# Attention and router kernel: a reciprocal, a group of transposes and a scatter change their places

## The chip, the cores and the metric

The kernel runs on one core of a Trainium2 chip. The metric is the device time of one execution in microseconds (us); less is better. A core has five engines with an instruction stream each, which meet only at semaphores: TensorE (PE: matmuls and transposes), VectorE (DVE), ScalarE (ACT), GpSimd (POOL) and SyncE (SP, which here issues transfers).

## What is computed

The input is 32 batches of 128 tokens with 256 features. Each batch attends causally with 16 heads of 16 features (queries from the normed `x`, keys and values from a context), then every token goes through one of 14 experts, chosen by a router. The reference, cut to its core:

```python
x = x + tanh(g_xattn[0]) * attention(layernorm(x), ctx, ctx, wq, wk, wv, dense)   # softmax(q k^T / 4 + causal mask) v
h = layernorm(x)
logits = h @ router_w                       # 14 experts
assignments = argmax(logits); weight = softmax(logits)[assignments]
x = x + tanh(g_ffn[0]) * weight * (gelu(h @ w1[e] + b1[e]) @ w2[e] + b2[e])   # e = assignments
```

## The kernel before

It has two stages. Stage one (up to about 330 us of the profile) does attention and routing, a batch in each step of a software pipeline that is written out by hand for each engine. Stage two goes through 45 slots of 128 tokens sorted by expert; the change doesn't touch it.

Each engine runs a function `step(t)` for t = 0 to 40. `t.back(k)` is the batch k steps back, so in one step an engine works on several batches at different points: scores, softmax and their transposes are those of batch b = t-3, attention's output and the residual those of c = t-4, the router's logits those of e = t-7, the rank of a token among its expert's those of f = t-8. The router works on pairs: in even steps from t = 8 DVE has a chain of small operations for e (L767 to L780, "the e chain"), in odd steps from t = 9 one for f (L740 to L761, "the f chain"). Steps 0 to 11 and 32 to 40 are written out, and steps 12 to 31 are a loop of four steps a turn. On each engine the order is that of the code; nothing is scheduled by a program.

The path of one step of stage one, with the names used below:

- PE computes the **scores** of b into banks 0 to 3 (L887, L892), after the keys have been masked (POOL, `mask_keys`, L427) and banks 0 to 3 are free.
- DVE takes the maxima of a bank's four heads (L652, `maxima(0)` to `maxima(3)`), and ACT the 16 exponentials with their row sums (L538), four for each q.
- PE transposes the exponentials of each q (L900). I call the four groups **T0, T1, T2, T3**; T0 and T2 go to bank 4, T1 and T3 to bank 5. DVE copies T0 and T1 out (L660), ACT copies T2 and T3 (L546). T3 may start only when DVE has copied T1.
- Between them PE has the projections of queries and keys (L878), the dense layer of c (L976, after DVE's L688) and the values of the next batch (L987).
- The **reciprocal** of the row sums (DVE L735, needs all 16 exponentials) goes to POOL, which spreads it over 256 columns (L441, `rinv_rep`). PE transposes that in the next step (**L951**, needs `rinv_rep_ready`), then attends with the probabilities (L908). Behind L951 all further work of that PE step is queued. DVE copies L951's output out (L678), between `maxima(0)` and `maxima(1)`.
- At the step's end DVE has the statistics of two layer norms (L785, L788, L792, L796), and then the next step's `maxima(0)`.
- POOL has L441, two inverse deviations (L412 and L414, twice), the biased residual (L466), in even steps from t = 10 two casts and the scatters of two batches' token names (L418, an indirect DMA of its own queue), and the key mask.

Of the kernel before, what the change touches and what calls it, by code (L numbers as in the profile page):

```python
# [112 lines left out]
def flamingo_kernel(nc, x, ctxt, gates, wq, wk, wv, wd, bqk, bv, bd, rw, w1b, w2, consts, out):  # L113
# [5 lines left out]
    with ExitStack() as ctx:  # L119
# [261 lines left out]
        @block.gpsimd  # L381
        def _(pool):
            done = [0]

            def link(ins):

                done[0] += 1
                ins.then_inc(setup_pool, 1)
                pool.wait_ge(setup_pool, done[0])

            pool.memset(half[:, :], -0.5)
            pool.memset(values, 0.0)
            pool.memset(seen[:, :], 0.0)
            pool.memset(ones_bf[:, :], 1.0)

            link(pool.memset(rows[:, 3, :], 0.0))
            pool.dma_start(token_rows[TOK:TOK + P, :], rows[:, 3, :]).then_inc(idle_written, 16)
            no_names = k_masked.rearrange("p r c v s -> p (r c v s)").bitcast(I32)[:, 0:NAMES // P * 2]
            link(pool.memset(no_names, NO_TOKEN))
            blank = token_names.rearrange("(p n) o -> p (n o)", p=P)  # L400
            for r in range(4):
                n = slice(r * NAMES // P // 2, (r + 1) * NAMES // P // 2)
                pool.dma_start(blank[:, n], no_names[:, n]).then_inc(name_stored[r], 16)
            def hold(sem_, value):

                wait(pool, sem_, value)
                if not isinstance(value, int):
                    pool.sem_inc(pool_waits, 1)

            def inverse_std(b, var, rs, counter, done_):  # L410

                pool.tensor_scalar(rs[:, b.slot, 0:1], var, EPS, None, ALU.add).then_inc(counter, 1)  # L412
                hold(counter, b.n + 1)
                pool.tensor_tensor(rs[:, b.slot, 1:2], rs[:, b.slot, 0:1], half[:, :], ALU.pow).then_inc(done_, 1)  # L414

            def scatter_name(b):

                pool.indirect_dma_start(  # L418
                    out=token_names, out_offset=bass.IndirectOffsetOnAxis(ap=pos[:, b.slot:b.slot + 1], axis=0),
                    in_=name[:, b.slot, :], in_offset=None).then_inc(name_stored[b.slot], 16)  # L420

            def mask_keys(n):

                hold(k_ready, n.n + 1)
                hold(scores_ready, n.n - 1)
                for ch in range(DC):
                    ins = pool.tensor_tensor(  # L427
                        k_masked[:, n.par, ch, :, :],
                        k_t[:, ch, :].rearrange("p (o s) -> p o s", o=1).to_broadcast([P, HT, P]),
                        const("headmask").rearrange("p (v o) -> p v o", o=1).to_broadcast([P, HT, P]),  # L430
                        ALU.mult)
                ins.then_inc(k_masked_ready, 1)

            def step(t):
                a1, a2, c, h, g = t.back(1), t.back(2), t.back(4), t.back(5), t.back(9)
                if c.ok():

                    hold(rinv_ready, c.n + 1)
                    hold(mixed_done, t.n - 4)
                    for gr in range(DC):  # L440
                        ins = pool.tensor_copy(  # L441
                            rinv_rep[:, gr * P:(gr + 1) * P].rearrange("p (j e w) -> p j e w", j=HQ, e=HT),
                            rinv[:, gr * HG:(gr + 1) * HG].rearrange("p (e j o) -> p j e o", j=HQ, o=1)
                            .to_broadcast([P, HQ, HT, DH]))
                    ins.then_inc(rinv_rep_ready, 1)
                if h.ok():

                    hold(moments2_ready, h.n + 1)
                    inverse_std(h, moments2[:, h.slot, 1:2], rstd2, rstd2_step, rstd2_ready)
                if a1.ok():  # L450

                    hold(moments_ready, a1.n + 1)
                    inverse_std(a1, moments[:, a1.slot, 1:2], rstd, rstd_step, rstd_ready)
                first = a2.static and a2.n == 0
                if first:
                    pool.wait_ge(idle_written, 16)
                    for r in range(4):
                        pool.wait_ge(name_stored[r], 16)
                    pool.wait_ge(consts_loaded, 16)
                    mask_keys(a2)  # L460
                    pool.wait_ge(resid_bias_ready, 1)
                if a2.ok():

                    hold(x_loaded[a2.slot], (a2.round + 1) * 16)
                    hold(x2_ready, a2.n - 3)
                    pool.tensor_tensor(x_biased[:, a2.slot, :], x_in[:, a2.slot, :], resid_bias,  # L466
                                       ALU.add).then_inc(x_used, 1)
                if g.ok() and g.par == 1:

                    for b in (g.back(1), g):  # L470
                        hold(name_stored[b.slot], b.round * 16 + 16)
                        pool.tensor_copy(name[:, b.slot, 0:1],
                                         const("token")[:, bass.ds(b.n, 1)]).then_inc(token_written, 1)
                    hold(token_written, g.n + 1)
                    hold(pos_ready, g.n + 1)
                    hold(weight_ready, g.n + 1)
                    scatter_name(g.back(1))
                if a2.ok() and not first:
                    mask_keys(a2)
                if g.ok() and g.par == 1:  # L480
                    scatter_name(g)

            run_steps(pool, step)


            for r in range(4):
                hold(row_stored[r], 16 * (B // 4))
            hold(tables_ready, 1)

            def fetch(r, s, rnd):  # L490

                hold(names_loaded[r], rnd * 16 + 16)
                pool.tensor_copy(fetch_idx[:, r:r + 1], slot_names[:, bass.ds(s, 1), 0]).then_inc(fetch_named, 1)
                hold(fetch_named, s + 1)
                pool.indirect_dma_start(  # L495
                    out=g_rows[:, r, :], out_offset=None, in_=token_rows,
                    in_offset=bass.IndirectOffsetOnAxis(ap=fetch_idx[:, r:r + 1], axis=0)
                ).then_inc(rows_fetched[r], 16)

            def store(r, s):  # L500

                hold(idx_ready, s + 1)
                hold(out_ready, s + 1)
                pool.indirect_dma_start(  # L504
                    out=out_rows, out_offset=bass.IndirectOffsetOnAxis(ap=g_name[:, r, 0:1], axis=0),
                    in_=g_out[:, r, :], in_offset=None, bounds_check=TOK - 1, oob_is_err=False
                ).then_inc(out_stored[r], 16)

            for k in range(R):
                fetch(k, k, 0)  # L510
            with pool.Fori(0, SLOTS // R - 1) as i:
                for k in range(R):
                    hold(base_ready, i * R + (k + 1))
                    fetch(k, i * R + (k + R), i + 1)
                    store(k, i * R + k)
            for k in range(R):
                store(k, SLOTS - R + k)
            for k in range(R):
                pool.wait_ge(out_stored[k], 16 * (SLOTS // R))
# [108 lines left out]
        def _(dve):  # L628
# [18 lines left out]
            def step(t):  # L647
# [82 lines left out]
                                      ALU.add).then_inc(x2_ready, 1)  # L730
                if b.ok():
                    transposed_probs(1)
                    dve.wait_ge(probs_ready, b.n * 4 + 4)
                    wait(dve, rinv_rep_ready, b.n)
                    dve.reciprocal(rinv[:, :], rsum[:, b.par, :]).then_inc(rinv_ready, 1)  # L735
                if f.ok() and f.par == 1:
                    base = (f.n - 1) * 4

# [50 lines left out]
                if c.ok():  # L789
                    dve.wait_ge(stats2_done, c.n + 1)  # L790
                    dve.sem_inc(vector_waits, 1)
                    dve.bn_aggr(moments2[:, c.slot, :], stats2[:, c.slot, :]).then_inc(moments2_ready, 1)  # L792
                if a.ok():
                    dve.wait_ge(stats_done, a.n + 1)
                    dve.sem_inc(vector_waits, 1)
# [72 lines left out]
        def _(pe):  # L868

            def step(t):  # L870
# [99 lines left out]
                if c.ok():  # L970
# [5 lines left out]
                        ins = pe.matmul(bank[7][:, D:2 * D], attn_t[:, ch * P:(ch + 1) * P], wd_sb[:, ch, :],  # L976
                                        start=(ch == 0), stop=(ch == DC - 1))
                    ins.then_inc(dense_done, 1)
                if b.ok():
                    wait(pe, mixed_ready, t.n - 3)  # L980
                    transpose_probs(1)
                if a.ok():

                    if a.static and a.n == 0:
# [3 lines left out]
                                        start=(ch == 0), stop=(ch == DC - 1))  # L988
                    ins.then_inc(v_done, 1)
                if b.ok():  # L990
                    pe.wait_ge(probs_t_vector, b.n * 2 + 1)
                    transpose_probs(2)
                if a1.ok() or h.ok():
# [134 lines left out]
```

## Time and profile before

| | |
|---|---|
| time, median of 3 runs | 533.33 us (532.53 to 534.54) |
| time of the profiled execution | 533.33 us |
| its span in the profile | 531.4 us |
| stage one, up to the last work on the router's table | about 330 us |
| PE busy over the span | 90% |
| DVE, ACT, POOL busy over the span | 62%, 61%, 51% |
| idle on DVE before the reciprocal, 32 times | 26.5 us |

The difference of 1.9 us between span and time lies around the span. A time in the rows is a start in us from the span's beginning, followed by a duration. The end of a matmul is modelled in such a trace, so for PE the starts are the better measure. A bracket at a row's end gives the engine's idle time ahead of it and what released it.

### The profile page before, as it was taken

The numbers are of one execution on the slowest core, as the hardware profiler recorded it, in microseconds if no ns is written. First come the engines' busy times: TensorE is split into PE (matmuls) and PEld (weight loads), VectorE is DVE, ScalarE is ACT, GpSimd is POOL, SyncE is SP. The second block draws the span as 40 slices with busy tenths as digits, with TensorE's granted clock in tenths as the row PEclk, the third lists the DMA queues.
The fourth block names the chain that finished last, engine by engine and source line by source line (L and its number), as shares of the span: only waits on it lengthen the run. The fifth ranks groups of instructions, "written<-read, shape, count | busy, mean of one in ns | idle before, by whom it ended". The sixth has DMA issues, their size and how long they took to land.

```text
span 531.4 us, 16942 instructions
## 1 busy us (share of the span) xinstructions
PE 478.5 (90%) x4893; PEld 414.7 (78%) x4894; DVE 331.9 (62%) x1046; ACT 324.7 (61%) x1459; POOL 272.4 (51%) x502
## 2 busy tenths in 40 slices
PE   2799999999999999999999973199999999999991
PEld 2578888888888888788888853089999999999880
DVE  1568798988888888888889866024343433434330
ACT  1589899898889889798898960033334243334320
POOL 5343536456456555645655434336555655555621
PEclk9999999999999999999999986589999999999997
DMA  7154564122121111212110101499889888887800
GB/s 248 45 182 134 168 192 146 48 57 65 51 69 50 66 43 50 69 49 69 40 59 20 43 21 41 90 339 292 259 269 290 280 267 271 289 262 235 297 2 1
DMA packets 37333, 72.65 MB, mean 137 GB/s; under 512 B 12585, under 2 KB 20911, under 8 KB 37296
## 3 DMA queue, kind: packets, MB, share of 16 engines
q10 hardware_dynamic: 7056, 29.72, 17.6%
q1 hardware_dynamic: 23184, 25.68, 15.8%
q0 software_dynamic: 7056, 16.79, 9.4%
q8 instruction: 19, 0.31, 0.2%
q14 instruction: 18, 0.15, 0.1%
HBM read 58.79 MB, written 15.07 MB: 139 GB/s over the span
## 4 chain that ended last, share of the span: by engine, by line
PE 44%; ACT 27%; DVE 11%; issue 9%; DMA 5%; POOL 2%; SPq 1%; DVEq 1%; ACTq 0%; another core or an unknown queue 0%; POOLq 0%
ACT arena L538 25%; PE bank L1047 14%; PE bank L1057 14%; PE bank L900 3%; DVE negmax L652 3%; PE bank L878 2%; PE bank L892 2%; DMA arena<-token_rows,arena 2%; PE bank L1034 2%; DMA arena<-x 2%; PE bank L976 1%; ACT arena L568 1%; DVE stats L785 1%; PE bank L908 1%; PE bank L987 1%
## 5 line engine op out<-in xcount | busy, mean ns | idle before, releaser
L538 ACT ACTIVATE arena<-bank,negmax 128x128 f32<-128x128 f32 x512 | 182.4, 405 | 40.3 <-DVE negmax L652 40.3
L538 ACT ACTIVATION_READ_ACCUMULATOR arena<-bank,negmax 128x1 f32 x512 | 124.8, 244 | 0.0
L608 ACT ACTIVATE arena<-bank,w_ring 128x128 f32<-128x128 f32 x180 | 51.5, 369 | 84.9 <-issue 44.6
L1047 PE MATMUL bank<-arena,w_ring 128*128 128x128 f32 x720 | 89.5, 278 | 0.6 <-issue 0.6
L652 DVE TENSOR_REDUCE negmax<-bank 128x4 f32<-128x512 f32 x128 | 84.1, 679 | 6.1 <-PE bank L892 4.6
L1057 PE MATMUL bank<-W,arena 128*128 x360 | 85.9, 382 | 1.2 <-DVE arena L847 1.0
L1047 PEld LDWEIGHTS bank<-arena,w_ring 128*128 128x128 f32 x720 | 85.6, 195 | 1.0 <-issue 1.0
L900 PE MATMUL bank<-C,arena 128*128 128x128 f32 x512 | 79.9, 280 | 5.5 <-ACT arena L538 4.0
L847 DVE SCALAR_TENSOR_TENSOR arena<-bank,arena 128x256 f32<-128x256 f32 x45 | 21.8, 484 | 100.2 <-PE bank L1057 87.0
L427 POOL TENSOR_TENSOR arena<-arena,C 128x256 f32<-128x256 f32 x64 | 37.9, 612 | 83.6 <-ACT arena L568 83.6
L900 PEld LDWEIGHTS bank<-C,arena 128*128 128x128 f32 x512 | 61.0, 143 | 20.5 <-ACT arena L538 9.1
L878 PE MATMUL bank<-arena 128*128 128x128 f32 x512 | 72.4, 286 | 0.5 <-issue 0.5
L1057 PEld LDWEIGHTS bank<-W,arena 128*128 128x128 f32 x360 | 64.9, 190 | 9.0 <-issue 1.8
L878 PEld LDWEIGHTS bank<-arena 128*128 128x128 f32 x512 | 63.6, 196 | 7.2 <-issue 7.2
L504 POOL DMA_INDIRECT out<-arena x45 | 45.9, 1021 | 42.3 <-DVE arena L840 19.7
L495 POOL DMA_INDIRECT arena<-token_rows,arena x45 | 44.8, 995 | 35.7 <-issue 30.7
L660 DVE COPY arena<-bank 128x512 f32<-128x512 f32 x64 | 44.0, 688 | 5.0 <-PE bank L900 3.0
L418 POOL DMA_INDIRECT token_names<-name,pos x32 | 33.5, 1046 | 15.8 <-issue 14.6
L414 POOL TENSOR_TENSOR rstd<-rstd,half 128x1 f32<-128x1 f32 x64 | 36.3, 567 | 9.3 <-POOL rstd L412 7.3
L546 ACT ACTIVATE arena<-bank 128x512 f32<-128x512 f32 x64 | 40.8, 651 | 0.0
L976 PE MATMUL bank<-arena 128*128 128x256 f32 x128 | 33.5, 384 | 2.3 <-DVE arena L688 2.3
L608 ACT ACT_TABLE_LOAD x8 | 10.3, 1283 | 40.8 <-issue 40.8
(109 smaller groups left out, 744.3 us busy)
## 6 DMA issues: line engine op xcount, KB each, us to landing
w_ring<-w1b ACTq DMA_DIRECT2D x45, 642.0 KB
token_rows<-rows SPq DMA_DIRECT2D x32, 256.0 KB, 2.2
W<-w SPq DMA_DIRECT2D x14, 512.0 KB
arena<-x SPq DMA_DIRECT2D x32, 128.0 KB, 2.1
arena<-ctxt SPq DMA_DIRECT2D x32, 128.0 KB, 2.1
arena<-token_names SPq DMA_DIRECT2D x45, 1.0 KB
arena<-token_rows,arena POOLq DMA_INDIRECT x45
out<-arena POOLq DMA_INDIRECT x45
```

The costliest lines, as they stand in the source:

```text
L495: pool.indirect_dma_start(out=g_rows[:, r, :], out_offset=None, in_=token_rows, in_offset=bass.IndirectOffsetOnAxis(ap=fetch_idx[:, r:r + ...
L504: pool.indirect_dma_start(out=out_rows, out_offset=bass.IndirectOffsetOnAxis(ap=g_name[:, r, 0:1], axis=0), in_=g_out[:, r, :], in_offset= ...
L538: ins = act.activation(probs[:, q, v, :], bank[q][:, v * P:(v + 1) * P], ACT.Exp, bias=negmax[:, b.par, h:h + 1], accum_out=rsum[:, b.par, ...
L546: act.activation(probs_t[:, q, :, :].rearrange("p v s -> p (v s)"), bank[4 + q % 2][:, :], ACT.Copy).then_inc(probs_t_scalar, 1)
L608: ins = act.activation(hid_t[:, k, ch, :], hid_bank[k][:, ch * P:(ch + 1) * P], ACT.Gelu, bias=w_ring[:, k, B1_AT + ch:B1_AT + ch + 1])
L652: dve.tensor_reduce(negmax[:, b.par, q * HQ:(q + 1) * HQ], bank[q][:, :].rearrange("p (v k) -> p v k", v=HQ), axis=AX_X, op=ALU.max, negat ...
L660: dve.tensor_copy(probs_t[:, q, :, :].rearrange("p v s -> p (v s)"), bank[4 + q % 2][:, :]).then_inc(probs_t_vector, 1)
L878: ins = pe.matmul(bank[6][:, at:at + P], w[:, ch, half_ * P:(half_ + 1) * P], src, start=(ch == 0), stop=(ch == DC - 1))
L900: ins = pe.transpose(bank[4 + q % 2][:, v * P:(v + 1) * P], probs[:, q, v, :], ident)
L976: ins = pe.matmul(bank[7][:, D:2 * D], attn_t[:, ch * P:(ch + 1) * P], wd_sb[:, ch, :], start=(ch == 0), stop=(ch == DC - 1))
L1047: ins = pe.matmul(hid_bank[r][:, f * P:(f + 1) * P], w_ring[:, r, at:at + P], g_xt[:, r, ch, :], start=(ch == 0), stop=(ch == DC - 1))
L1057: ins = pe.matmul(bank[5][:, 0:D], hid_t[:, r, ch, :], W2[:, bass.ds(ex, 1), ch, :].rearrange("p e n -> p (e n)"), start=(ch == 0), stop=( ...
```

## The change

Three things move, and nothing is added or dropped:

1. On DVE the reciprocal, with its two waits, goes from behind `transposed_probs(1)` (L660 of T1) to a place behind the router's chain, both `bn_stats` and the first `bn_aggr` (L792).
2. On PE the group T1, with its wait on `mixed_ready`, goes from ahead of the values' matmul (L987) to behind it.
3. On POOL the second of a pair's two scatters goes from behind the key mask to ahead of it.

```diff
@@ POOL
                     hold(weight_ready, g.n + 1)
-                    scatter_name(g.back(1))
+                    for b in (g.back(1), g):
+                        pool.indirect_dma_start(
+                            out=token_names, out_offset=bass.IndirectOffsetOnAxis(ap=pos[:, b.slot:b.slot + 1], axis=0),
+                            in_=name[:, b.slot, :], in_offset=None).then_inc(name_stored[b.slot], 16)
                 if a2.ok() and not first:
                     mask_keys(a2)
-                if g.ok() and g.par == 1:
-                    scatter_name(g)
@@ DVE
                 if b.ok():
                     transposed_probs(1)
-                    dve.wait_ge(probs_ready, b.n * 4 + 4)
-                    wait(dve, rinv_rep_ready, b.n)
-                    dve.reciprocal(rinv[:, :], rsum[:, b.par, :]).then_inc(rinv_ready, 1)
...
                     dve.bn_aggr(moments2[:, c.slot, :], stats2[:, c.slot, :]).then_inc(moments2_ready, 1)
+                if b.ok():
+                    dve.wait_ge(probs_ready, b.n * 4 + 4)
+                    wait(dve, rinv_rep_ready, b.n)
+                    dve.reciprocal(rinv[:, :], rsum[:, b.par, :]).then_inc(rinv_ready, 1)
                 if a.ok():
                     dve.wait_ge(stats_done, a.n + 1)
@@ PE
                     ins.then_inc(dense_done, 1)
-                if b.ok():
-                    wait(pe, mixed_ready, t.n - 3)
-                    transpose_probs(1)
                 if a.ok():
...
                     ins.then_inc(v_done, 1)
                 if b.ok():
+                    wait(pe, mixed_ready, t.n - 3)
+                    transpose_probs(1)
                     pe.wait_ge(probs_t_vector, b.n * 2 + 1)
                     transpose_probs(2)
```

In the kernel after, line numbers are 4 to 8 lower on these engines. The order on DVE in an odd step, from behind the copy of T1 up to the first `bn_aggr`, before:

```order
L735 RECIPROCAL rinv<-rsum 128x16
L740 TENSOR_REDUCE exp_sum<-exp_logits 128x2
L742 TENSOR_TENSOR pair_seen<-onehot 128x14
L745 TENSOR_TENSOR rank_at<-rank_at,onehot 128x28
L748 RECIPROCAL exp_inv<-exp_sum 128x2
L751 TENSOR_TENSOR seen<-seen,pair_seen 128x14
L753 TENSOR_REDUCE pos_f<-rank_at 128x2
L758 TENSOR_SCALAR name<-exp_inv,gate 128x2
L761 CAST pos<-pos_f 128x2
L785 BN_STATS stats2<-rows 128x6
L788 BN_STATS stats<-arena 128x6
L792 BN_AGGR moments2<-stats2 128x2
```

The same place on DVE after the change:

```order
L732 TENSOR_REDUCE exp_sum<-exp_logits 128x2
L734 TENSOR_TENSOR pair_seen<-onehot 128x14
L737 TENSOR_TENSOR rank_at<-rank_at,onehot 128x28
L740 RECIPROCAL exp_inv<-exp_sum 128x2
L743 TENSOR_TENSOR seen<-seen,pair_seen 128x14
L745 TENSOR_REDUCE pos_f<-rank_at 128x2
L750 TENSOR_SCALAR name<-exp_inv,gate 128x2
L753 CAST pos<-pos_f 128x2
L777 BN_STATS stats2<-rows 128x6
L780 BN_STATS stats<-arena 128x6
L784 BN_AGGR moments2<-stats2 128x2
L788 RECIPROCAL rinv<-rsum 128x16
```

The reciprocal of the row sums has moved behind eleven instructions; behind it come the second `bn_aggr` and the next step's `maxima(0)`.

The order on PE from T0 (bank 4) to the transposes of the normed input (L1002), before:

```order
L900 MATMUL bank4<-C,arena 128x128 x4
L878 MATMUL bank6<-arena 128x128 x4
L976 MATMUL bank7<-arena 128x256 x2
L900 MATMUL bank5<-C,arena 128x128 x4
L987 MATMUL bank0<-arena 128x256 x2
L900 MATMUL bank4<-C,arena 128x128 x4
L1002 MATMUL bank6<-C,arena 128x128 x2
```

And after the change:

```order
L896 MATMUL bank4<-C,arena 128x128 x4
L874 MATMUL bank6<-arena 128x128 x4
L972 MATMUL bank7<-arena 128x256 x2
L980 MATMUL bank0<-arena 128x256 x2
L896 MATMUL bank5<-C,arena 128x128 x4
L896 MATMUL bank4<-C,arena 128x128 x4
L997 MATMUL bank6<-C,arena 128x128 x2
```

T1 (bank 5) has changed places with the values' matmul (bank 0), and T2 follows it directly.

## Rows read from the trace of the kernel before

**Rows 1.** The page's first line.

```profile
span 531.4 us, 16942 instructions
```

**Rows 2.** Timeline, DVE's reciprocal in six steps (start, duration, operation, idle before).

```profile
54.18 0.25 DVE L735 RECIPROCAL rinv<-rsum 128x16 f32<-128x16 f32 x1 [0.94 <-ACT arena L538]
63.27 0.25 DVE L735 RECIPROCAL rinv<-rsum 128x16 f32<-128x16 f32 x1 [0.64 <-ACT arena L538]
...
100.23 0.25 DVE L735 RECIPROCAL rinv<-rsum 128x16 f32<-128x16 f32 x1 [0.91 <-ACT arena L538]
...
174.87 0.25 DVE L735 RECIPROCAL rinv<-rsum 128x16 f32<-128x16 f32 x1 [0.83 <-ACT arena L538]
...
193.82 0.25 DVE L735 RECIPROCAL rinv<-rsum 128x16 f32<-128x16 f32 x1 [0.82 <-ACT arena L538]
...
212.37 0.25 DVE L735 RECIPROCAL rinv<-rsum 128x16 f32<-128x16 f32 x1 [0.83 <-ACT arena L538]
```

**Rows 3.** Timeline, DVE: e chain, T0's copy and what follows it, f chain, maxima.

```profile
203.22 0.12 DVE L767 TENSOR_REDUCE route_max<-logits 128x2 f32<-128x28 f32 x1
...
205.01 0.16 DVE L792 BATCH_NORM_AGGREGATE moments<-stats 128x2 f32<-128x6 f32 x1
...
208.48 0.69 DVE L660 COPY arena<-bank 128x512 f32<-128x512 f32 x1
...
209.09 0.40 DVE L666 TENSOR_SCALAR rows<-rows,moments,rstd 128x256 f32<-128x256 f32 x1
...
210.85 0.68 DVE L660 COPY arena<-bank 128x512 f32<-128x512 f32 x1
...
212.54 0.12 DVE L740 TENSOR_REDUCE exp_sum<-exp_logits 128x2 f32<-128x28 f32 x1
...
214.20 0.16 DVE L792 BATCH_NORM_AGGREGATE moments<-stats 128x2 f32<-128x6 f32 x1
...
214.43 0.18 DVE L796 BATCH_NORM_AGGREGATE moments<-stats 128x2 f32<-128x6 f32 x1
...
214.95 0.69 DVE L652 TENSOR_REDUCE negmax<-bank 128x4 f32<-128x512 f32 x1 [0.34 <-issue]
```

**Rows 4.** Timeline, PE: L951 of three steps, the scores' start, T0, L976, T1.

```profile
196.15 0.42 PE L951 MATMUL bank<-C,arena 128*128 128x128 f32 x2
...
203.66 0.40 PE L887 MATMUL bank<-later_bf,rows_of_bf 32*128 32x128 bf16 x16
...
205.49 0.42 PE L951 MATMUL bank<-C,arena 128*128 128x128 f32 x2
...
207.84 0.60 PE L900 MATMUL bank<-C,arena 128*128 128x128 f32 x4
...
209.17 1.03 PE L976 MATMUL bank<-arena 128*128 128x256 f32 x4
...
210.04 0.60 PE L900 MATMUL bank<-C,arena 128*128 128x128 f32 x4
...
214.70 0.42 PE L951 MATMUL bank<-C,arena 128*128 128x128 f32 x2
```

**Rows 5.** Timeline, POOL in an even step (the reciprocal's spreading, scatters, key mask).

```profile
194.34 0.54 POOL L441 COPY arena<-rinv 128x128 f32<-128x128 f32 x2 [0.48 <-DVE rinv L735]
...
200.08 1.08 POOL L418 DMA_INDIRECT token_names<-name,pos  x1 [1.03 <-issue]
201.91 1.18 POOL L427 TENSOR_TENSOR arena<-arena,C 128x256 f32<-128x256 f32 x2 [0.75 <-ACT arena L568]
203.25 1.03 POOL L418 DMA_INDIRECT token_names<-name,pos  x1 [0.16 <-issue]
```

**Rows 6.** Timeline, a step without a router chain on DVE: the next `maxima(0)`.

```profile
56.26 0.69 DVE L652 TENSOR_REDUCE negmax<-bank 128x4 f32<-128x512 f32 x1 [0.88 <-PE bank L892]
```

**Rows 7.** Stretches: busy of PE, PEld, DVE, ACT, POOL, then granted clock, DMA share, GB/s.

```profile
175.48:212.98 37.50, 37.22 (x466) 31.24 (x465) 32.34 (x107) 32.42 (x159) 20.76 (x45) 1.00 0.17 56
...
314.00:318.00 4.00, 3.31 (x20) 2.89 (x19) 3.00 (x12) 3.12 (x12) 0.56 (x3) 0.68 0.18 66
```

More of the change, by code:

```diff
@@ L414, in inverse_std @@
                 pool.tensor_tensor(rs[:, b.slot, 1:2], rs[:, b.slot, 0:1], half[:, :], ALU.pow).then_inc(done_, 1)
[L416 to L420, printed above, removed]
             def mask_keys(n):
```

## The prediction

> **What bounds the kernel now.** I read the page first, for the span of 531.4 us [rows 1]. Its shares over the whole span don't separate the stages, so I went to the timeline of stage one. From step 15 to step 19, a full turn of the loop, the reciprocal moves from 174.87 to 212.37 us [rows 2]: 37.50 us for four steps, 9.37 us a step. That step length, 26 times over, is what the change can alter. Stage two doesn't contain the moved instructions, and I leave it as it is.
>
> What closes on itself in 9.37 us? DVE idles 0.83 us until the last exponential is done, then starts the reciprocal at 212.37 [rows 2]; behind it run the router's chain and the statistics, and only at 214.95, 2.58 us later, `maxima(0)` [rows 3], on which ACT's next 16 exponentials wait. So the loop is: exponentials, reciprocal, chain, maxima, exponentials. The proof that the chain is in it: in a step without a chain, from 54.18 to 63.27, the step took 9.09 us and `maxima(0)` waited 0.88 us for PE's scores instead of following DVE's own work [rows 2, 6]. PE is hardly less loaded: 37.22 us of those 37.50 busy, at a granted clock of 1.00, which is 2.4 GHz [rows 7]. Two limits therefore lie close together, 9.37 by ACT and DVE, and about 9.1 by the scores. A change that helps the first by adding anything to a path through PE can lose.
>
> **The reciprocal on DVE.** Taken alone, it frees DVE of the 0.83 us wait: the chain could start as soon as T1 is copied. The chain itself and the 0.25 us of the reciprocal stay. But whoever waits for the reciprocal now gets it later, and that is PE: DVE to POOL to L951, behind which the whole PE step is queued. Before, the reciprocal started at 212.37 and L951 at 214.70, 2.33 us later [rows 2, 4], while the hand-over needs only 0.52 (193.82 to 194.34) plus POOL's 0.54 [rows 2, 5] plus a semaphore. So about 1.2 us of slack hid it. The move puts L740 to L792 ahead of it: 1.66 us from 212.54 to 214.20, or 1.79 from 203.22 to 205.01 in an even step [rows 3]. The slack isn't enough unless T1's copy comes correspondingly early.
>
> **T1 behind the values on PE.** L976 takes 0.87 us of PE from start to start (209.17 to 210.04), and L987 is of the same shape, so T1 starts 0.87 later, at 210.91 instead of 210.04 [rows 4]. Its copy on DVE follows a group by 0.64 us (T0 at 207.84, copy at 208.48) and so starts at 211.55 instead of 210.85 [rows 3, 4]: 0.70 us of the 0.83 that the first edit freed are given back at once. The wait for exponentials has become a wait for T1. The wait on `mixed_ready` that moves along was passed long before in either place and costs nothing. PE's total work is unchanged.
>
> **The new loop.** These two edits close a loop that doesn't contain ACT at all: L951, T0, values, T1, copy, chain, reciprocal, POOL, next L951. Its length, by rows of the same step:
> - L951 to T1's new start: 205.49 to 210.91, 5.42 us [rows 4]. PE runs this without a gap, so it can't shrink.
> - T1 to its copy 0.64, and from the copy's start to the next DVE instruction 0.61 (208.48 to 209.09) [rows 3, 4].
> - The chain up to L792: 1.79 even, 1.66 odd. From L792 to the reciprocal 0.23, as from L792 (214.20) to L796 (214.43) [rows 3].
> - Reciprocal to POOL's start 0.52, POOL 0.54 [rows 2, 5].
> - POOL to PE: no row shows PE released by it. The bounds are 0 and 0.2; the nearest, PE to DVE, is 0.04 after a group's end (208.48 against 207.84 + 0.60) [rows 3, 4]. I take 0.1.
>
> Sum: 5.42 + 0.64 + 0.61 + 0.23 + 0.52 + 0.54 + 0.10 = 8.06, plus 1.79 = 9.85 in even steps, plus 1.66 = 9.72 in odd ones, 9.79 in the mean. Against 9.37 that is +0.41 us a step, and it shows as a wait of about half a microsecond on PE ahead of L951.
>
> Does any other path give more? ACT starts its exponentials earlier relative to L951, since `maxima(0)` (now 0.5 us ahead of L951 instead of behind it) no longer waits for anything; T0 doesn't wait for them. Scores follow T3, which waits for the last exponential as before. `maxima(1)` waits for L678 and thus for L951, but ACT has four exponentials of work meanwhile. So nothing else is near, but for POOL.
>
> **The scatter on POOL.** In even steps both scatters stand ahead of the key mask. The first starts 3.93 us after L951 of that step (200.08 against 196.15 [rows 4, 5]), ends 1.08 later, the second takes 0.16 + 1.03 [rows 5], and the mask, which began at 201.91, begins at 202.5 to 202.65 and ends 1.18 later, at about 203.75 instead of 203.09. Scores started at 203.66 [rows 4], so this alone costs 0.1 to 0.2 us of PE at most. In the new loop POOL's earlier work starts about 0.2 us later against L951: mask done at 203.95, scores 0.1 behind it, and from their start to L951 1.83 us as before (203.66 to 205.49), so 205.9 against 196.15, 9.7 us with 0.15 either way. That lies beside the 9.85 of the even step. I take it as hidden, with 0.15 us in every second step as the upper bound, 2 us in all. In return L441 no longer waits behind a scatter in even steps; in the sum above I already count POOL as free.
>
> **How many steps.** Chain and values together occur in steps 8 to 33. Twenty are in the loop: 20 x 0.41 = 8.2 us. Six are written out; there a step took 9.24 us before (63.27 to 100.23 in four steps [rows 2]), and the new loop too has fewer register instructions in its hand-overs; I take four fifths of the loop's loss, +0.33 a step, 2.0 us, an estimate. At the pipeline's end the late reciprocal delays one or two last steps by about 0.5 us together. Sum +10.7 us. The profiled execution takes 531.4 in its span and 533.33 as a whole, the same as the median, so I predict **544.0 us**.
>
> **Rivals.** (1) *Faster.* The wait on DVE goes and nothing replaces it: L951 isn't reached before `rinv_rep` is there, and a step falls to the 9.09 us of chainless ones [rows 2, 6]. For 20 steps at 9.37 and six at 9.24 this is -6.5 us, **527 us**. The Trainium skill speaks for this side (Perfetto Trace Analysis, Optimization Strategy): find the gaps of the engine in question, and make what ends them start sooner. Applied to DVE's regular gap ahead of the reciprocal, the rule gives this rival's time. The decision point in the rows: the new loop would have to be 0.7 us shorter than its sum, about the 0.70 by which T1's copy is late. (2) *No change.* The loop is shorter by some 0.4 us, because a hand-over is quicker than its row or because part of a wait overlaps: 9.37 again, **533 us**. (3) *The mask.* The second scatter is what PE waits for in even steps, the path being 0.3 to 0.5 us over 9.85: 13 x 0.3 to 0.5 = 4 to 6 us on top, **549 us**. (4) *The clock.* PE now pauses in every step. In the tail, where it pauses for more than a microsecond, the granted clock is 0.68 in a stretch [rows 7], a mixture of 1.2 and 2.4 GHz; if pauses of half a microsecond did this, a step would grow by about 1 us, **565 us**. Against it: over the 37.50 us of steady steps, with their short pauses, it is 1.00. The Trainium skill (TensorE: Matmul & The Clock Gate, Why this matters for your kernels) also names idle gaps between bursts of matmuls as what lowers the throughput; by that alone the rival would have its 565 us.
>
> **Chances.** Forecast 0.70, mask 0.10, clock 0.03, other slower cases between 536 and 540 (part of the loss hidden) 0.03, no change 0.06, faster 0.08. Slower by over 0.5% therefore 0.86, within 0.5% 0.06, faster 0.08; 0.5%, 2.7 us, is about what a measurement of this kernel can tell from none. For the range: seven hand-over terms with about 0.15 us of error together over 26 steps are 4 us down to 540, and a little of partial hiding below that, 537; upward 4 us and the mask's 2, 550.
>
> **What would show it.** In the profile after: a step of 9.7 to 9.9 us in the loop; PE idle about 0.5 us ahead of L951's successor line, released by POOL's spreading; no idle on DVE before the reciprocal, but about 0.6 us before T1's copy, released by PE; ACT's idle before its first exponential no longer the largest; stage two unchanged. The prediction is wrong if `rinv_rep` is ready before PE gets to that transpose, or if the step comes out at 9.4 or less.

## The result, and the profile after

The kernel after takes 541.5 us (median of four runs, 540.46 to 541.8) against 532.93 us before; the ratio is 1.0152, with a 95% interval of 1.0125 to 1.018. That is slower, as forecast, by 8.6 us where 10.7 were forecast, and inside the range of 537 to 550. The profiled execution is a little above the median, 542.62 us with a span of 540.7, so its differences from the profile before add up to 9.3 us (540.7 against 531.4).

The page of the kernel after; its first line answers to [rows 1], then come the chain that ended last, by engine, and three of the costliest groups (busy time, mean ns of one | idle before, releaser):

```profile
span 540.7 us, 16942 instructions
...
PE 66%; DVE 8%; issue 8%; ACT 6%; DMA 5%; POOL 3%; SPq 1%; DVEq 0%; POOLq 0%; ACTq 0%
...
L533 ACT ACTIVATE arena<-bank,negmax 128x128 f32<-128x128 f32 x512 | 180.4, 381 | 37.6 <-DVE negmax L647 36.3
...
L655 DVE COPY arena<-bank 128x512 f32<-128x512 f32 x64 | 44.3, 692 | 23.3 <-PE bank L896 21.7
...
L435 POOL COPY arena<-rinv 128x128 f32<-128x128 f32 x64 | 16.8, 291 | 63.2 <-DVE rinv L788 63.2
```

The chain and the exponentials on the page of the kernel before:

```profile
PE 44%; ACT 27%; DVE 11%; issue 9%; DMA 5%; POOL 2%; SPq 1%; DVEq 1%; ACTq 0%; another core or an unknown queue 0%; POOLq 0%
...
L538 ACT ACTIVATE arena<-bank,negmax 128x128 f32<-128x128 f32 x512 | 182.4, 405 | 40.3 <-DVE negmax L652 40.3
```

ACT's part of the chain fell from 27% to 6%, and PE's rose from 44% to 66%. DVE idles 23.3 us ahead of its copies, nearly all of it for PE's transposes, where before it idled for the exponentials. One forecast sign is missing: ACT still idles 36.3 us for the maxima ahead of its exponentials, hardly less than the 40.3 before. What changed is that the exponentials hardly lie on the chain that ended last any more.

The timeline, with the start of an odd step (191.07), an even step (from 200.69) and the beginning of the next: PE, DVE and POOL (start, duration, operation, idle before). In the row at 206.12 T1 and T2 are merged. These rows answer to [rows 3, 4, 5]; L947 was L951, L655 was L660, L788 was L735, L435 was L441:

```profile
191.07 0.44 PE L947 MATMUL bank<-C,arena 128*128 128x128 f32 x2 [0.36 <-POOL arena L435]
...
200.69 0.44 PE L947 MATMUL bank<-C,arena 128*128 128x128 f32 x2 [0.27 <-POOL arena L435]
...
206.12 1.04 PE L896 MATMUL bank<-C,arena 128*128 128x128 f32 x8
...
206.76 0.69 DVE L655 COPY arena<-bank 128x512 f32<-128x512 f32 x1 [0.60 <-PE bank L896]
...
207.02 1.22 POOL L421 TENSOR_TENSOR arena<-arena,C 128x256 f32<-128x256 f32 x2
...
207.37 0.17 DVE L759 TENSOR_REDUCE route_max<-logits 128x2 f32<-128x28 f32 x1
...
207.68 0.60 DVE L763 TENSOR_TENSOR shifted<-logits,route_max 128x28 f32<-128x28 f32 x1
...
209.46 0.17 DVE L784 BATCH_NORM_AGGREGATE moments<-stats 128x2 f32<-128x6 f32 x1
...
209.56 0.25 DVE L788 RECIPROCAL rinv<-rsum 128x16 f32<-128x16 f32 x1
...
210.07 0.53 POOL L435 COPY arena<-rinv 128x128 f32<-128x128 f32 x2 [1.84 <-DVE rinv L788]
...
210.66 0.44 PE L947 MATMUL bank<-C,arena 128*128 128x128 f32 x2 [0.35 <-POOL arena L435]
```

It can be read as one round of the predicted loop: PE starts L947 as soon as POOL has spread the reciprocal, runs to T1 (206.12), DVE waits 0.60 us for T1 and copies it, works through the chain, makes the reciprocal, and POOL and PE take it up. From 200.69 to 210.66 it takes 9.97 us; odd steps take 9.62 (191.07 to 200.69). PE's marked wait ahead of L947 is 0.27 to 0.36 us, less than the half microsecond that was forecast. Over a turn of four steps the reciprocal moves like this, the answer to [rows 2]:

```profile
179.94 0.25 DVE L788 RECIPROCAL rinv<-rsum 128x16 f32<-128x16 f32 x1
...
219.13 0.25 DVE L788 RECIPROCAL rinv<-rsum 128x16 f32<-128x16 f32 x1
```

39.19 us for four steps, 9.80 a step, where the prediction had 9.79 and the kernel before 9.37. None of these rows shows an idle DVE before the reciprocal, as forecast. The 9.37 is itself uneven; behind the three starts of L951 in [rows 4] comes this one, at the end of the step in which the loop turns:

```profile
224.44 0.42 PE L951 MATMUL bank<-C,arena 128*128 128x128 f32 x2
```

Where the 9.3 us arise, by the starts of L951 and L947: nothing up to step 12 (102.63 before, 102.74 after), 8.6 in the 20 loop steps, and nothing in the written-out steps 32 and 33. The one after takes back 1.8 us (the last L951 is at 318.07, the last L947 at 324.94), and the rest of stage one adds 2.3 again. In that step the granted clock differed: in the kernel before it was 0.50 between 314 and 316 us, after 1.69 us of idle PE ahead of 312.48; in the kernel after it stayed at 1.00 up to 324 and was 0.50 from 326 on. That fits the swing, but no run separates it from the waits there. Stage two is unchanged: its first transposes start at 344.46 before and 353.67 after, 9.2 us apart, and 9.3 us is the whole difference.

### The profile page after: what moved, and what is told of

Read it like the earlier page. It is cut to its first block, busy times and chain, and to the rows that moved or that the text cites. A ratio compares the mean times of both kernels' runs of the same rounds, so it can differ in the third digit from the quotient of the medians.

```text
span 540.7 us, 16942 instructions
## 1 busy us (share of the span) xinstructions
PE 482.0 (89%) x4893; PEld 418.6 (77%) x4894; DVE 336.3 (62%) x1046; ACT 330.9 (61%) x1459; POOL 271.0 (50%) x502
## 4 chain that ended last, share of the span: by engine, by line
PE 66%; DVE 8%; issue 8%; ACT 6%; DMA 5%; POOL 3%; SPq 1%; DVEq 0%; POOLq 0%; ACTq 0%
PE bank L1042 14%; PE bank L1052 14%; PE bank L874 10%; PE bank L896 6%; PE bank L904 5%; ACT arena L533 5%; PE bank L972 5%; PE bank L980 4%; PE bank L947 2%; DMA arena<-token_rows,arena 2%; PE bank L888 2%; PE bank L1029 2%; DMA arena<-x 2%; POOL arena L435 1%; DVE stats L777 1%
## 5 line engine op out<-in xcount | busy, mean ns | idle before, releaser
L533 ACT ACTIVATE arena<-bank,negmax 128x128 f32<-128x128 f32 x512 | 180.4, 381 | 37.6 <-DVE negmax L647 36.3
L533 ACT ACTIVATION_READ_ACCUMULATOR arena<-bank,negmax 128x1 f32 x512 | 112.4, 219 | 0.0
L896 PE MATMUL bank<-C,arena 128*128 128x128 f32 x512 | 73.8, 276 | 5.3 <-ACT arena L533 5.1
L896 PEld LDWEIGHTS bank<-C,arena 128*128 128x128 f32 x512 | 58.2, 141 | 16.3 <-ACT arena L533 6.8
L655 DVE COPY arena<-bank 128x512 f32<-128x512 f32 x64 | 44.3, 692 | 23.3 <-PE bank L896 21.7
L435 POOL COPY arena<-rinv 128x128 f32<-128x128 f32 x64 | 16.8, 291 | 63.2 <-DVE rinv L788 63.2
L541 ACT ACTIVATE arena<-bank 128x512 f32<-128x512 f32 x64 | 39.4, 617 | 1.1 <-PE bank L896 0.2
```

The source lines that it names most:

```text
L533: ins = act.activation(probs[:, q, v, :], bank[q][:, v * P:(v + 1) * P], ACT.Exp, bias=negmax[:, b.par, h:h + 1], accum_out=rsum[:, b.par, ...
L541: act.activation(probs_t[:, q, :, :].rearrange("p v s -> p (v s)"), bank[4 + q % 2][:, :], ACT.Copy).then_inc(probs_t_scalar, 1)
L655: dve.tensor_copy(probs_t[:, q, :, :].rearrange("p v s -> p (v s)"), bank[4 + q % 2][:, :]).then_inc(probs_t_vector, 1)
L896: ins = pe.transpose(bank[4 + q % 2][:, v * P:(v + 1) * P], probs[:, q, v, :], ident)
```

## Experiments

The theory of the prediction, **A**: the reciprocal's late place and T1's late place together close a loop over PE, DVE and POOL, and neither alone makes it the longest. **B**: the late reciprocal costs by itself. **C**: T1 does. And one that came from the rows above, **M**: the 0.60 us of DVE's L763, which the same operation did in 0.18 before, is a hold by POOL's key mask (207.02 to 208.24), which the moved scatter has pushed under the e chain.

**Each move alone.** Reciprocal only:

```diff
                     transposed_probs(1)
-                    dve.wait_ge(probs_ready, b.n * 4 + 4)
-                    wait(dve, rinv_rep_ready, b.n)
-                    dve.reciprocal(rinv[:, :], rsum[:, b.par, :]).then_inc(rinv_ready, 1)
...
                     dve.bn_aggr(moments2[:, c.slot, :], stats2[:, c.slot, :]).then_inc(moments2_ready, 1)
+                if b.ok():
+                    dve.wait_ge(probs_ready, b.n * 4 + 4)
+                    wait(dve, rinv_rep_ready, b.n)
+                    dve.reciprocal(rinv[:, :], rsum[:, b.par, :]).then_inc(rinv_ready, 1)
```

> Only the reciprocal's move on DVE; T1 and the scatter as before. Theory A (the loop L951, T0, T1, copy, chain, reciprocal, POOL, L951 needs both moves): without T1 behind the values the loop is 0.70 us shorter than the 9.80 a step that the kernel after shows, 9.1, below what PE itself needs (9.1 to 9.3), so a step takes 9.1 to 9.3 and the kernel 527 to 532 us, with no wait on PE ahead of the transpose of rinv_rep. Theory B (the late reciprocal costs by itself, T1 is incidental): 540 to 542 us, with that wait.

Measured: 529.55 us against 533.18, ratio 0.9944 (0.9917 to 0.9971). The move that looked like the cause is a gain by itself. B is out. PE's L952 there (L951 before) at the start of an even step (193.65) and of the next odd one (202.98), the POOL copy that feeds it, and between them the key mask with one operation of the e chain:

```profile
192.97 0.53 POOL L441 COPY arena<-rinv 128x128 f32<-128x128 f32 x2 [1.56 <-DVE rinv L793]
...
193.65 0.42 PE L952 MATMUL bank<-C,arena 128*128 128x128 f32 x2
...
199.25 1.18 POOL L427 TENSOR_TENSOR arena<-arena,C 128x256 f32<-128x256 f32 x2 [0.64 <-ACT arena L568]
...
199.82 0.65 DVE L767 TENSOR_TENSOR route_eq<-logits,route_max 128x28 f32<-128x28 f32 x1
...
202.40 0.53 POOL L441 COPY arena<-rinv 128x128 f32<-128x128 f32 x2 [0.78 <-DVE rinv L793]
...
202.98 0.44 PE L952 MATMUL bank<-C,arena 128*128 128x128 f32 x2
```

Odd steps now take 9.05 us, even ones 9.32, without a wait on PE that the profile marks. But in the even step the copy ends at 202.93 and PE starts at 202.98: the hand-over has no slack left even here. The rows show a reason. L767, which took 0.19 us in the kernel before, takes 0.65 and ends at 200.47, just behind the mask's end at 200.43. So M's hold occurs without the scatter's move too: the chain, now earlier, has moved under the mask. With the 0.46 us of this hold the loop's sum is about 9.4 us even without T1's 0.70 (9.61 from the kernel without the scatter's move below, less 0.70, plus 0.46), beside the 9.32 measured. In even steps, then, the late reciprocal and the hold are enough to close the loop, an estimate that no run tests by itself. The second half of A, that neither move alone makes the loop the longest, is shown for odd steps only.

T1 only:

```diff
-                if b.ok():
-                    wait(pe, mixed_ready, t.n - 3)
-                    transpose_probs(1)
                 if a.ok():
...
                 if b.ok():
+                    wait(pe, mixed_ready, t.n - 3)
+                    transpose_probs(1)
                     pe.wait_ge(probs_t_vector, b.n * 2 + 1)
```

> Only T1 behind the values on PE. Theory A: T1's copy ends on DVE at about the time when the last exponential is done, so DVE's wait ahead of the reciprocal shrinks from 0.83 to about 0.1 us, the reciprocal starts when it did, and the time is 533 us within 1. Theory C (T1 alone makes the loss): 540 us or more.

Measured: 533.58 us against 533.18, ratio 1.0007 (0.9987 to 1.0027): no difference. DVE there, copy of T1 and reciprocal:

```profile
201.79 0.69 DVE L660 COPY arena<-bank 128x512 f32<-128x512 f32 x1 [0.60 <-PE bank L900]
202.64 0.25 DVE L735 RECIPROCAL rinv<-rsum 128x16 f32<-128x16 f32 x1 [0.16 <-ACT arena L538]
```

The wait for exponentials has shrunk from 0.83 to 0.16 us, and 0.60 us of waiting for T1 stands in its place. C is out as well.

Scatter only:

```diff
                     scatter_name(g.back(1))
+                    scatter_name(g)
                 if a2.ok() and not first:
                     mask_keys(a2)
-                if g.ok() and g.par == 1:
-                    scatter_name(g)
```

> Only the second scatter ahead of the key mask. Theory A as predicted (the mask is hidden): 533 us within 1. Theory M (the mask now runs on POOL while DVE works on the router's e chain, and one DVE operation with two inputs from SBUF is held until POOL's mask ends, as the 0.60 us instead of 0.18 of that operation in the kernel after suggests): the e chain lies in the loop of this kernel too, so each of the 10 to 12 even steps grows by 0.2 to 0.4 us, 535 to 538 us.

Measured: 534.86 us against 533.18, ratio 1.0035 (1.0015 to 1.0054): a small loss, a little under the 535 to 538 that M gave and a little over the 533 within 1 of "hidden". In this kernel the mask and then the spreading run beside three operations of the e chain:

```profile
203.45 1.18 POOL L427 TENSOR_TENSOR arena<-arena,C 128x256 f32<-128x256 f32 x2
...
204.34 0.34 DVE L769 TENSOR_TENSOR route_eq<-logits,route_max 128x28 f32<-128x28 f32 x1
204.58 0.52 POOL L441 COPY arena<-rinv 128x128 f32<-128x128 f32 x2
204.61 0.30 DVE L770 TENSOR_TENSOR shifted<-logits,route_max 128x28 f32<-128x28 f32 x1
204.84 0.31 DVE L772 TENSOR_TENSOR route_order<-route_eq,C 128x28 f32<-128x28 f32 x1
```

L769 ends at 204.68, just behind the mask's end at 204.63; each of the other two ends just behind one of POOL's two copies. The first two took 0.19 and 0.18 us in the kernel before; the third took 0.32 there too, so it adds nothing, and no run shows why it was long there.

**The kernel after without the scatter's move** (reciprocal and T1 moved; the scatter's lines as before):

> The kernel after with the scatter's move undone: reciprocal late, T1 behind the values, the second scatter behind the mask. Theory M: the e chain's stretched operation is back at 0.18 us, an even step of the loop falls from 9.97 to about 9.65 us, and the kernel takes 538 to 539 us instead of 541.5. If the stretched operation has nothing to do with the mask's place: 541 to 542 us, even steps 9.97.

Measured: 536.49 us, ratio to before 1.0065 (1.0041 to 1.0088), so by the two ratios about 4.6 us faster than the kernel after. Steps in the loop take 9.58 to 9.63, even ones too, and the stretched operation has a median of 0.18 us. M holds, and I expected too little of it: 20 steps from 9.80 to 9.61 are 3.8 us. The profiled execution took 540.74 us, above all others of this kernel, and what makes up the rest isn't settled.

**Is POOL in the loop?** The spreading on POOL done twice, in either kernel, the first time into a buffer that nobody reads:

```diff
+                    for gr in range(DC):
+                        pool.tensor_copy(
+                            rinv_pad[:, gr * P:(gr + 1) * P].rearrange("p (j e w) -> p j e w", j=HQ, e=HT),
...
                     for gr in range(DC):
                         ins = pool.tensor_copy(
                             rinv_rep[:, gr * P:(gr + 1) * P].rearrange("p (j e w) -> p j e w", j=HQ, e=HT),
```

> The kernel after, with the spreading of the reciprocal on POOL done twice (first into a buffer that nobody reads, 0.5 us more). Theory A (POOL lies in the loop that bounds a step): every one of the 20 loop steps grows by about 0.5 us, from 9.80 to 10.3, the written-out ones by less, and the kernel takes 550 to 554 us. Rival (PE or the scores bound the step, POOL has slack): 541.5 to 543.

> The kernel before, with the same doubled spreading on POOL. By the rows the hand-over had about 1.2 us of slack there in odd steps, and 0.6 in even ones, where POOL starts it behind the second scatter: 533 to 534 us. If the spreading was on the path before as well: 540 us or more.

Measured: the kernel after 553.52 us, ratio to before 1.0398 (1.0376 to 1.042); the kernel before 533.58 against 532.43, ratio 1.0019 (1.0003 to 1.0034). The same half microsecond costs 12 to 13 us in one and about 1 in the other. The loop steps of the kernel after grew from 9.62 and 9.97 to 10.10 and 10.44:

```profile
205.39 0.25 DVE L794 RECIPROCAL rinv<-rsum 128x16 f32<-128x16 f32 x1
205.91 0.53 POOL L436 COPY rinv_pad<-rinv 128x128 f32<-128x128 f32 x2 [2.37 <-DVE rinv L794]
206.38 0.54 POOL L441 COPY arena<-rinv 128x128 f32<-128x128 f32 x2
206.97 0.44 PE L953 MATMUL bank<-C,arena 128*128 128x128 f32 x2 [0.75 <-POOL arena L441]
```

**The reciprocal less late**, behind the router's chain but ahead of the statistics; first in the kernel after, then alone in the kernel before:

```diff
+                if b.ok():
+                    dve.wait_ge(probs_ready, b.n * 4 + 4)
+                    wait(dve, rinv_rep_ready, b.n)
+                    dve.reciprocal(rinv[:, :], rsum[:, b.par, :]).then_inc(rinv_ready, 1)
                 if c.ok():
                     dve.wait_ge(x2_ready, c.n + 1)
...
```

The same lines are taken out at their old place, which isn't shown.

> The kernel after, with the reciprocal two statistics and an aggregate earlier: behind the router's chain, ahead of bn_stats. T1 and the scatters stay moved. Theory A: the loop gets shorter by the 0.75 us of L777 to L784, so 9.05 to 9.2, below what PE and the scores need (9.05 in odd steps, 9.32 in even ones, as with the reciprocal alone); 529 to 532 us. If T1's place itself costs something beyond the loop: 535 or more.

> The kernel before, with only the reciprocal moved, and only behind the router's chain, ahead of bn_stats. The reciprocal comes 0.75 us earlier than with the whole move alone, which by theory A had slack already: 529.5 us within 1, no difference from it. Rival: PE's wait was not fully gone there (even steps at 9.32): up to 3 us faster, 527.

Measured: in the kernel after 532.07 us, ratio to before 0.9995 (0.9982 to 1.0008). Moving the reciprocal by three instructions (L777, L780, L784) takes back the whole loss. It doesn't become a gain: steps take 9.18 to 9.39, and 9.6 at the loop's turn, 9.37 in the mean as in the kernel before. The closed loop alone, 0.75 us shorter than in the kernel after, would allow 9.2 and 8.9, so something else bounds a step there; no run shows what. Alone in the kernel before, 528.40 against 532.43, ratio 0.993 (0.9908 to 0.9952): faster than both kernels, and with the lowest median of all. Its L952 at the start of an odd step and the two behind it:

```profile
202.52 0.42 PE L952 MATMUL bank<-C,arena 128*128 128x128 f32 x2
...
211.54 0.41 PE L952 MATMUL bank<-C,arena 128*128 128x128 f32 x2
...
221.04 0.42 PE L952 MATMUL bank<-C,arena 128*128 128x128 f32 x2
```

The odd step takes 9.02 us and the even one behind it, at the loop's turn, 9.50; the other even steps take 9.15. Four steps (184.34 to 221.04) are 36.70 us, against 36.74 with the whole move (184.61 to 221.35), where every even step takes 9.32. So in the loop the earlier place brings almost nothing, as theory A had it, and the rival in the expectation isn't borne out. The difference from the whole move's 529.55 is about the size of the intervals.

**The hold, tried by itself.** The kernel after with the mask in quarters:

```diff
-                    ins = pool.tensor_tensor(
-                        k_masked[:, n.par, ch, :, :],
...
+                    for v in range(HT):
+                        ins = pool.tensor_tensor(
+                            k_masked[:, n.par, ch, v:v + 1, :],
```

> The kernel after, with the key mask on POOL written as four instructions of 128x128 instead of two of 128x256, the same data. Theory M (a DVE operation with two inputs from SBUF is held until the POOL instruction under way ends): the held operation of the e chain, 0.60 us before, ends with the running quarter, so it takes 0.2 to 0.4 us; an even step falls from 9.97 to 9.75 or so and the kernel to 539 to 541 us. If the hold lasts as long as the mask as a whole, or comes from something else: 0.60 us stays, 541.5 us or a little more.

Measured: 541.31 us, ratio to before 1.0139 (1.0103 to 1.0176), so the kernel's time didn't fall as I expected. The held operation did what M says. First the kernel after, then this one; both rows are the operation's view by its line, with the durations in ns, least, median and greatest:

```profile
L763 DVE TENSOR_TENSOR shifted<-logits,route_max x16: 179/602/604, 72.5 to 336.4; 128x28 f32<-128x28 f32 x16
```

```profile
L764 DVE TENSOR_TENSOR shifted<-logits,route_max x16: 178/384/402, 72.2 to 337.5; 128x28 f32<-128x28 f32 x16
```

The median fell from 602 to 384 ns. But the e chain as a whole fell only from 2.09 us to 2.01 (207.49 to 209.50), since the operation ahead of the held one now takes 0.29 us instead of 0.19. By the loop's sum that is 0.08 us off an even step, 9.89, and most even steps took 9.87 to 9.97. Besides, four quarters take POOL longer, and the mask now ends later than PE wants it. The timeline of this kernel, POOL's mask, the chain, the scores that need the mask, and the hand-over to PE:

```profile
207.15 1.52 POOL L422 TENSOR_TENSOR arena<-arena,C 128x128 f32<-128x128 f32 x4
...
207.49 0.17 DVE L760 TENSOR_REDUCE route_max<-logits 128x2 f32<-128x28 f32 x1
...
207.70 0.29 DVE L763 TENSOR_TENSOR route_eq<-logits,route_max 128x28 f32<-128x28 f32 x1
...
208.77 0.40 PE L884 MATMUL bank<-later_bf,rows_of_bf 32*128 32x128 bf16 x16 [0.41 <-issue]
...
209.50 0.16 DVE L785 BATCH_NORM_AGGREGATE moments<-stats 128x2 f32<-128x6 f32 x1
...
210.11 0.53 POOL L436 COPY arena<-rinv 128x128 f32<-128x128 f32 x2 [1.44 <-DVE rinv L789]
...
210.69 0.44 PE L948 MATMUL bank<-C,arena 128*128 128x128 f32 x2
```

The mask ends at 208.67 and the scores start at 208.77, behind an idle time that the view puts down to no releaser; most even steps show no wait on PE ahead of L948 any more. That fits the prediction's third rival, the path over the mask, coming to within a tenth of the loop. No run separates the two further. But the spreading still ends at 210.64, 0.05 us ahead of L948.

## Why the prediction was right, and where it was off

- *What bounds the kernel before*: right. Ending DVE's wait alone brings a turn of four steps from 37.49 us to 36.74 and odd steps to 9.05, about the 9.09 that a chainless step had shown. Two readings were loose. The steps named 15 to 19 are 19 to 23, which changes nothing. And the 9.37 is a mean of uneven steps: L951 starts at 196.15, 205.49, 214.70 and 224.44, so they take 9.34, 9.21 and, at the loop's turn, 9.74. The 2.58 us from the reciprocal to `maxima(0)` at 214.95 were read at such a turn and hold 0.34 us of idle DVE, which is no part of the chain. In the kernel after, the turn costs nothing (9.97 like any even step). Away from the turn, then, a step lost 0.4 to 0.6 us, and at it 0.2.
- *The reciprocal's slack of about 1.2 us*: right in odd steps. Alone, the move is a gain of 0.56%, about half of what the rival "faster" gave. That rival had the right sign for one edit and the wrong one for the three together, for the reason given: T1's copy is 0.70 us late. In even steps the slack was used up without T1, by the late place and the hold of 0.46 us that came with it, which the prediction didn't look for.
- *T1 costs nothing by itself, but gives back 0.70 us*: right, by the kernel with T1 only and by the 0.60 us that DVE waits for T1 in the kernel after.
- *The loop*: right in its path and in its mean, 9.80 against 9.79, and shown by the doubled copy. The mean is right partly because two terms were off in opposite directions. The gap from L792 to the reciprocal was taken as 0.23 us and is 0.10 (209.46 to 209.56). The even chain was taken as 1.79 and is 2.09 (207.37 to 209.46), through the hold. The odd chain, taken as 1.66, is 1.75. So even steps came to 9.97 instead of 9.85, odd ones to 9.62 instead of 9.72.
- *The scatter*: this step failed. It was taken as hidden, with 2 us in all as the upper bound, and the only path considered was the one over PE. Alone it costs 0.35%, and on top of the two other moves about 0.9%, by a way that the step didn't look at: the mask meets the e chain on DVE.
- *The written-out steps*: mis-sized. Six steps at +0.33 were 2.0 us; steps 8 to 12 show 9.31 us a step (65.49 to 102.74) instead of 9.57, against 9.24 before, and steps 32 and 33 add nothing. In step 10 the hand-over to PE took 0.87 us (92.42 to 93.29) instead of the 1.16 of the sum, and nothing was held on DVE. The sum of 10.7 was 8.2 for the loop, 2.0 for these steps and 0.5 for the end; the profiled executions show 8.6, 0.1 and 0.6. So these steps are most of the difference between forecast and result, and the rest is that the profiled execution after lay above its median.
- *The clock*: no part in the loop. The granted clock is 1.00 there in either kernel (from 102.60 to 290 us before, from 102.70 to 298 after), with the pauses of about 0.3 us in every step after. Over the whole span it is 0.965 before and 0.962 after.

## What to carry to other kernels

An idle engine ahead of a late operand is not the same as time to be gained: before an operation is moved back, add up the path of those who wait for it, from the consumer round to the producer again, and compare that round with the step. A second move that costs nothing alone can use the very slack that the first one needs, so moves like these are worth trying one by one; here one of three was a gain of 0.6%, the three together a loss of 1.5%, and the reciprocal alone, three instructions less late, one of 0.7%, which can't be told from the 0.6%. When an instruction moves in time on GpSimd or on VectorE, look also at what the other of the two does at the new time: here both the moved scatter and the earlier chain brought an operation under the key mask.

## What the runs showed of the hardware

An operation of VectorE that reads two inputs from SBUF was held until the GpSimd instruction under way had ended: 0.60 us instead of 0.18 for 128x28 elements under an instruction of 128x256 in the kernel after, 0.65 instead of 0.19 with the reciprocal's move alone, and 0.38 under an instruction of 128x128. The Trainium skill states this (SBUF — State Buffer, SBUF: two separate sides): such an operation and a GpSimd instruction that reads SBUF take the shared pair of ports as an exclusive lock, the one that comes first for its whole instruction. The rows agree; the rule would have priced the scatter's step, had it been weighed there.
